# Layer 1 of a two-layer graph kernel: three gate buffers behind the read, quotients and statistics one batch later

### What does this kernel compute?

```python
def layer0(V, adj, w1, w2, w3, bias):
    return (adj == 1) @ (V @ w1) + (adj == 2) @ (V @ w2) + (adj == 3) @ (V @ w3) + bias

def layer1(X, adj, W, b, we1, be1, we2, be2):
    h = X @ W.T + b
    e = (h @ we1 + be1) + (h @ we2 + be2).T
    e = where(e >= 0, e, 0.01 * e)                  # leaky relu
    scores = where(adj > 0, e, -9e15)
    return softmax(scores, axis=1) @ h

x = layernorm(x + layer0(x, adj, ...))              # x: 8192 x 128 f32
x = layernorm(x + layer1(x, adj, ...))              # adj: 8192 x 8192 int32, of 0 and 1
```

### Which lines change?

Behind the read, from batch 51 on, the gates take three buffers in turn: the two of before and the bytes of y_turned, which is free once the last table is ready. ScalarE then waits for the batch that held the same buffer last (three before, by the list HELD) and no longer for the one two before. The spread bits keep their two buffers. The quotients, statistics, root, reciprocal and output of an ended group each come one batch later; the collect and the projection stay where they are. v2 gets a second buffer, so that the quotients wait for the output of the group two before, and the wait for the output of the group before moves to the reciprocal.

```diff
@@ -89,8 +89,13 @@
 
 PRIOR = [max([p for p in range(q) if SEGS[p][0] == SEGS[q][0]], default=None) for q in range(NQ)]
 ADDS = [q for q in range(NQ) if PRIOR[q] is not None]
-AFTER = 8
+AFTER = 9
 AGAIN = (K, K + 1, K + 2)
+
+ROOM = max(m for m in range(NB) if SLOTS[m] <= K + START) + 3
+GATE = [m % 2 if m < ROOM else (2, (ROOM - 2) % 2, (ROOM - 1) % 2)[(m - ROOM) % 3] for m in range(NB)]
+
+HELD = [max([p for p in range(m) if GATE[p] == GATE[m]], default=None) for m in range(NB)]
 NSLOT = SLOTS[-1] + 1
 assert NB == 128
 
@@ -145,9 +150,9 @@
         xr = [in_raw[:, 4096 * n:4096 * (n + 1)].bitcast(F32).rearrange("p (t d) -> p t d", d=D) for n in range(3)]
         xr_b = in_raw[:, 3 * 4096:].bitcast(F32).rearrange("p (t d) -> p t d", d=D)
         num = in_raw[:, 0:4 * GT * (D + 1)].bitcast(F32).rearrange("p (t d) -> p t d", d=D + 1)
-        v2, ob0, ob1 = [in_raw[:, 4096 + 2048 * n:4096 + 2048 * (n + 1)].bitcast(F32)
-                        .rearrange("p (t d) -> p t d", d=D) for n in range(3)]
-        out_sb = [ob0, ob1]
+        v2_0, v2_1, ob0, ob1 = [in_raw[:, 4096 + 2048 * n:4096 + 2048 * (n + 1)].bitcast(F32)
+                                .rearrange("p (t d) -> p t d", d=D) for n in range(4)]
+        v2, out_sb = [v2_0, v2_1], [ob0, ob1]
         parts = sb("part_in", [P, 2, GR], F32)
         part_in = [parts[:, n, :] for n in range(2)]
         x1_in = [U0[:, 2048 * (n + 2):2048 * (n + 3)].bitcast(F32).rearrange("p (t d) -> p t d", d=D)
@@ -220,6 +225,9 @@
         E0t, E1t = [e.rearrange("p (t c) -> p t c", t=GT) for e in (E0, E1)]
         y_high, y_low = ps[:, 4, :], ps[:, 5, :]
         y_high_t, y_low_t = [y.rearrange("p (t c) -> p t c", t=GT) for y in (y_high, y_low)]
+
+        gate_bufs = [GN[:, 0:4096], GN[:, 4096:8192],
+                     yT[:, :, :].rearrange("p h i -> p (h i)").bitcast(U8)]
 
         def half(k, h):
             n = 4096 * (2 * (k % 2) + h)
@@ -567,13 +575,10 @@
                 ge(e, s_l0, 2 * (k - 1) + h + 1)
                 spread(U0[:, 4096 * h:4096 * (h + 1)], bits_of(k // NCH, k % NCH), h).then_inc(s_u0, 1)
 
-            def slot_of(t, m):
-                return t[:, 4096 * (m % 2):4096 * (m % 2 + 1)]
-
             def masks(m):
                 q, g, c, _, _ = BATCH[m]
                 ge(e, s_bat, m - 1)
-                u, n = slot_of(UP, m), slot_of(GN, m)
+                u, n = UP[:, 4096 * (m % 2):4096 * (m % 2 + 1)], gate_bufs[GATE[m]]
                 spread(u, bits_of(g // 2, c), g % 2).then_inc(s_unp, 1)
                 u, n = u.bitcast(U16), n.bitcast(U16)
                 e.wait_ge(s_unp, m + 1)
@@ -690,16 +695,16 @@
                 e.reciprocal(rd[:, :], num[:, :, D]).then_inc(s_rd, 1)
                 e.wait_ge(s_rd, f + 1)
                 e.wait_ge(s_x1i[f % 2], 16 * (f // 2 + 1))
-                ge(e, s_out, f)
+                ge(e, s_out, f - 1)
                 for t in range(GT):
-                    ins = e.scalar_tensor_tensor(v2[:, t, :], num[:, t, 0:D], rd[:, t:t + 1], x1_in[f % 2][:, t, :],
+                    ins = e.scalar_tensor_tensor(v2[f % 2][:, t, :], num[:, t, 0:D], rd[:, t:t + 1], x1_in[f % 2][:, t, :],
                                                  ALU.mult, ALU.add)
                 ins.then_inc(s_v2, 1)
 
             def statistics2(f):
                 e.wait_ge(s_v2, f + 1)
                 for t in range(GT):
-                    ins = e.bn_stats(st2[:, t, :], v2[:, t, :])
+                    ins = e.bn_stats(st2[:, t, :], v2[f % 2][:, t, :])
                 ins.then_inc(s_st2, 1)
                 e.wait_ge(s_st2, f + 1)
                 for t in range(GT):
@@ -710,6 +715,7 @@
 
             def rs2_of(f):
                 e.wait_ge(s_sd2, f + 1)
+                ge(e, s_out, f)
                 e.reciprocal(rs2[:, :], sd2[:, :]).then_inc(s_rs2, 1)
                 e.wait_ge(s_rs2, f + 1)
                 e.scalar_tensor_tensor(nm2[:, :], mv2[:, :, 0], -1.0, rs2[:, :], ALU.mult, ALU.mult).then_inc(s_nm2, 1)
@@ -717,13 +723,13 @@
             def after(m):
                 for q in ended(m - 1):
                     collect(q)
-                for q in ended(m - 3):
+                for q in ended(m - 4):
                     if q >= LOWS:
                         quotients(q - LOWS)
-                for q in ended(m - 4):
+                for q in ended(m - 5):
                     if q >= LOWS:
                         statistics2(q - LOWS)
-                for q in ended(m - 6):
+                for q in ended(m - 7):
                     if q >= LOWS:
                         rs2_of(q - LOWS)
 
@@ -964,12 +970,15 @@
 
             def gates(m):
                 q, g, c, _, _ = BATCH[m]
-                ge(e, s_bat, m - 1)
+                if HELD[m] is not None:
+                    e.wait_ge(s_bat, HELD[m] + 1)
+                if GATE[m] == 2:
+                    e.wait_ge(s_lo, NS)
                 e.wait_ge(s_row[q % 2], 16 * (q // 2 + 1))
                 e.wait_ge(s_er, max(c, g // 2) + 1)
                 for j in range(JC):
-                    n = 4096 * (m % 2) + GR * j
-                    ins = e.activation(GN[:, n:n + GR].bitcast(I8), e1row[:, q % 2, :], ACT.Sign,
+                    n = GR * j
+                    ins = e.activation(gate_bufs[GATE[m]][:, n:n + GR].bitcast(I8), e1row[:, q % 2, :], ACT.Sign,
                                        bias=t2[:, JC * c + j:JC * c + j + 1])
                 ins.then_inc(s_gate, 1)
 
@@ -1036,17 +1045,17 @@
                 if f >= 2:
                     e.wait_ge(s_store[f % 2], 16 * (f // 2))
                 for t in range(GT):
-                    ins = e.activation(out_sb[f % 2][:, t, :], v2[:, t, :], ACT.Identity, bias=nm2[:, t:t + 1],
+                    ins = e.activation(out_sb[f % 2][:, t, :], v2[f % 2][:, t, :], ACT.Identity, bias=nm2[:, t:t + 1],
                                        scale=rs2[:, t:t + 1])
                 ins.then_inc(s_out, 1)
 
             def after(m):
                 for q in ended(m - 1):
                     a_c(q)
-                for q in ended(m - 5):
+                for q in ended(m - 6):
                     if q >= LOWS:
                         sd2_of(q - LOWS)
-                for q in ended(m - 7):
+                for q in ended(m - 8):
                     if q >= LOWS:
                         out_of(q - LOWS)
 
@@ -1180,9 +1189,10 @@
                     if q == 0:
                         e.wait_ge(s_setc, 1)
                 e.wait_ge(s_pos, m + 1)
+                both = UP[:, 4096 * (m % 2):4096 * (m % 2 + 1)], gate_bufs[GATE[m]]
                 for j in range(JC):
-                    n = 4096 * (m % 2) + GR * j
-                    for k, mask in enumerate((UP, GN)):
+                    n = GR * j
+                    for k, mask in enumerate(both):
                         for i in range(2):
                             ins = e.matmul(z_bank(q, k), tab[:, c, 2 * k + i, j, :], mask[:, n:n + GR].bitcast(F8A),
                                            start=first and j == 0 and i == 0, stop=final and j == JC - 1 and i == 1)
```

### Where does the old version spend its time?

The page is one execution under the profiler, slowest core; times in us unless marked ns, Lnnn a source line. Parts: engine busy times, 40 slices in busy tenths (PEclk is TensorE's granted clock), DMA queues, the critical chain, the costliest instruction groups (busy, mean ns, idle before and its releaser), DMA issues.

```text
span 1647.6 us, 19425 instructions
## 1 busy us (share of the span) xinstructions
PE 1435.8 (87%) x6934; PEld 666.6 (40%) x6934; DVE 1090.1 (66%) x2432; ACT 982.0 (60%) x1536; POOL 116.1 (7%) x154
## 2 busy tenths in 40 slices
PE   0766686798899999999999996999999998998996
PEld 0323233344344444444444442444444444444443
DVE  3566565777778777768768748476565766666563
ACT  2332613625646655555654658578778788788774
POOL 1110111110101011110111011000000000000000
PEclk9998898999999999999999998999999999999998
DMA  9999888896896887987987511000001000100100
GB/s 121 129 123 94 92 85 87 98 117 72 105 113 74 105 80 75 112 81 80 110 82 90 64 52 52 7 26 26 19 13 47 26 26 26 52 27 26 33 0 14
DMA packets 124164, 109.60 MB, mean 67 GB/s; under 512 B 4960, under 2 KB 115104, under 8 KB 124064
## 3 DMA queue, kind: packets, MB, share of 16 engines
q0 software_dynamic: 67584, 67.12, 45.1%
q1 hardware_dynamic: 56480, 41.20, 8.7%
HBM read 296.49 MB, written 13.14 MB: 188 GB/s over the span
## 4 chain that ended last, share of the span: by engine, by line
PE 47%; DVE 19%; ACT 18%; DMA 10%; issue 6%; SPq 0%; DVEq 0%; ACTq 0%
PE ps L1187 29%; PE ps L1146 14%; ACT neg_masks L972 13%; DMA edges<-x 6%; DVE neg_masks L581 3%; DMA e_row<-e_scratch 3%; DVE pos_masks L583 2%; DVE seen L543 2%; DVE adj_in L540 2%; PE ps L1155 2%; ACT packed_bf L957 2%; DVE edge_masks L562 1%; DMA e_scratch<-e_turned 1%; DVE adj_in L548 1%; DVE tables L644 1%
## 5 line engine op out<-in xcount | busy, mean ns | idle before, releaser
L972 ACT ACTIVATE neg_masks<-e_row,cols 128x512 int8<-128x512 f32 x1024 | 640.4, 708 | 184.1 <-PE ps L1187 138.0
L1187 PE MATMUL ps<-pos_masks,tables 128*128 128x512 fp8e4 x2048 | 616.0, 383 | 66.0 <-DVE pos_masks L583 58.3
L1187 PE MATMUL ps<-neg_masks,tables 128*128 128x512 fp8e4 x2048 | 615.4, 382 | 0.0
L1146 PE MATMUL ps<-edge_masks,tables 128*128 128x512 fp8e4 (+1 forms) x2048 | 468.3, 388 | 0.0
L1187 PEld LDWEIGHTS ps<-pos_masks,tables 128*128 128x128 f16 x2048 | 197.0, 98 | 323.4 <-issue 96.8
L581 DVE TENSOR_TENSOR neg_masks<-pos_masks,neg_masks 128x2048 uint16<-128x2048 uint16 x128 | 158.5, 1238 | 253.4 <-ACT neg_masks L972 252.0
L1187 PEld LDWEIGHTS ps<-neg_masks,tables 128*128 128x128 f16 x2048 | 201.7, 98 | 246.7 <-issue 8.7
L1146 PEld LDWEIGHTS ps<-edge_masks,tables 128*128 128x128 f16 x2048 | 202.7, 100 | 236.4 <-issue 19.3
L957 ACT ACTIVATE packed_bf<-packed 128x1024 bf16<-128x1024 uint8 x64 | 67.5, 1055 | 299.1 <-DVE packed L552 299.1
L562 DVE TENSOR_SCALAR edge_masks<-edges 128x512 uint16<-128x512 uint16 x512 | 114.7, 287 | 160.9 <-PE ps L1146 131.0
L583 DVE TENSOR_TENSOR pos_masks<-pos_masks,neg_masks 128x2048 uint16<-128x2048 uint16 x128 | 156.8, 1225 | 4.4
(11 more groups left out here) (116 smaller groups left out, 599.8 us busy)
## 6 DMA issues: line engine op xcount, KB each, us to landing
adj_in<-adj POOLq DMA_DIRECT2D x128, 512.0 KB, 11.9
e_row<-e_scratch SPq DMA_DIRECT2D x34, 256.0 KB, 4.6
part_scratch<-a_c_rows SPq DMA_DIRECT2D x18, 256.0 KB, 4.6
part_in<-part_scratch SPq DMA_DIRECT2D x18, 256.0 KB, 3.0
edges<-x SPq DMA_DIRECT2D x8, 512.0 KB, 11.8
x_rows<-x SPq DMA_DIRECT2D x8, 512.0 KB, 7.3
x_scratch<-x SPq DMA_DIRECT2D x8, 512.0 KB, 10.7
edge_masks<-x_scratch SPq DMA_DIRECT2D x16, 256.0 KB, 3.3
```

The lines of the kernel that those rows point to most:

```text
L972: ins = e.activation(GN[:, n:n + GR].bitcast(I8), e1row[:, q % 2, :], ACT.Sign, bias=t2[:, JC * c + j:JC * c + j + 1])
L1146: ins = e.matmul(ps[:, h, :], v_hl[:, i, JC * c + j, :], U0[:, n:n + GR].bitcast(kind), start=c == 0 and j == 0 and i == 0, stop=c == NCH ...
L1187: ins = e.matmul(z_bank(q, k), tab[:, c, 2 * k + i, j, :], mask[:, n:n + GR].bitcast(F8A), start=first and j == 0 and i == 0, stop=final a ...
```

### How fast was the old version?

| what | value |
|---|---|
| three runs | 1648.62, 1655.66, 1657.33 us (median 1655.66) |
| the profiled execution | 1649.26 us, span 1647.6 us |
| PE busy over the span | 1435.8 us (87%) |
| DVE, ACT busy over the span | 1090.1 us (66%), 982.0 us (60%) |
| 1200 to 1250 us | PE 48.54, DVE 32.26, ACT 36.52 us busy, granted clock 1.00 |
| 1350 to 1400 us | PE 45.10, DVE 31.68, ACT 42.74 us busy, granted clock 1.00 |
| eight gates of a batch (L972, ACT) | 5.01 us |
| bits spread (L562), AND (L581), XOR (L583) of a batch, DVE | 0.89, 1.23, 1.23 us |
| a group's collect, last two parts (L668, L671), DVE | 0.69, 0.69 us |
| a group's statistics behind the first part (L706, L709), DVE | 0.38, 0.17 us |
| a group's exponential with its table load, root with its table load, output (ACT) | 1.06 + 1.28, 0.20 + 1.28, 1.63 us |

### What was expected?

Behind the read TensorE was taken to set the pace, waiting for masks. Some 44 us removed, less 7 us and 2 us, gave net 35 us: from 1655.7 or 1649.3 us to 1618 us, between 1605 and 1637.

### Faster or slower?

New time over old: 0.9845, so faster.

| what | before | after |
|---|---|---|
| median of four runs | 1652.14 us | 1628.51 us (1624.06 to 1630.76) |
| ratio, 95% interval | | 0.9845 [0.9813, 0.9877] |
| the profiled execution, its span | 1647.6 us | 1627.6 us |
| PE busy over the span | 1435.8 us (87%) | 1437.8 us (88%) |
| behind the read (from batch 50's XOR to the end of the span) | 616.4 us | 588.6 us |

The kernel is 23.6 us faster by the medians; the two traces differ by 27.8 us in the stretch that the change touches (before, the XOR of batch 50 starts at 1031.2 us of 1647.6; after, at 1039.0 of 1627.6).

A forecast was written before the change was run, and what follows sets the result against it.

The forecast's parts named there:

- The loop of the gates: Behind the read, gates begin only when the batch two before is multiplied; opening this for 77 batches removes some 44 us.
- the quotients' wait for the projection: On VectorE behind the read: the quotients stop waiting for the projection, off the path, so no gain was counted.
- The collision on VectorE: In eight groups of four batches, statistics fall behind the next group's collect: 0.9 us each, 7 us lost.
- The missing term: ScalarE in a group of four: its own work, 20 + 5.5 us, was claimed to fit into 28.7 us.
- The first batches: The first batches behind the read, which keep two buffers, were claimed to lose 2 us.
- The way to slower: On VectorE, collect, statistics and exponents pile up: 16 groups give 53 us back, time 1665 us; chance of slower 0.03.

The follow-up runs named there:

- e1: Not a run but data in the kernel: its row for a later group is loaded through the DMA queue and read by ScalarE's gates; no time of its own.

### Why was the prediction right in direction and named too large a gain?

The forecast was 1618 us, between 1605 and 1637, from a gain of 35 us; measured were 1628.5 us and a gain of 23.6 us by the medians, 27.8 us by the traces in the stretch behind the read (from the XOR of batch 50 to the end). The time lies inside the range, 10.5 us above the value named. That it does is owed to the width of the range as well: a cost of 8.4 us was not in the sum.

- **The loop of the gates.** The forecast was that the waits of TensorE behind the read come from gates that may only start when the batch two before is multiplied, that a third buffer opens this loop, and that it is worth 44 us (34.2 us of named waits, about 10 us of drains at each batch). Right in mechanism and size: with the third buffer alone, every later step of a group in the batch where it stood before, the kernel took 1607.5 us against 1651.6 us before, 44 us less, and the stretch behind the read 572.4 us against 616.4 us. Of these 44.0 us TensorE's idle time gives 34.2 and its busy time 9.8, of which about 1 us is no gain of the buffer: the stretch begins within the matmuls of batch 49, and these ran at a higher granted clock than before (0.81 and 0.71 over the batch). **This is the main cause of the measured gain**; the later quotients and statistics bring none of it. With two gate buffers they made the kernel slower, 1688.3 us; with two gate buffers and the row load issued ahead of the store 13 us faster than before, 1641.1 us; and beside the third buffer they brought nothing even at best, with the row load and the statistics both out of the way. The forecast also had the quotients' wait for the projection off the path; so it was: with the third buffer alone VectorE stood 61.2 us for it, and TensorE waited for no mask.
- **The collision on VectorE.** The forecast was that in the eight groups of four batches the statistics fall behind the next group's collect and cost 0.9 us each, 7 us in all. Right: with the row load out of the way four batches took 29.48 us, with the statistics moved off the collect as well 28.52 us, and the stretch behind the read shrank by 7.4 us. In the full change as it was measured this cost is mostly hidden behind the larger one of the next point, and the two were only taken away in this order.
- **The missing term, the step that failed.** The forecast let ScalarE's own work in a group of four, 20 us of gates and 5.5 us of group work, fit into the 28.7 us that TensorE needs. That counted ScalarE's busy time, and not what it waits for. The later output delays the store, and in the DMA queue's program order the load of a later group's row of e1, which the gates read, stands behind that store. With four batches in a group the first gates that need the row come directly after the output, and ScalarE stands 5.5 us for it: 20.0 + 5.5 + 5.5 = 31.0 us, where the steady groups took 30.6 to 30.8 us and 28.5 us would do. With the row load issued ahead of the store the waits were gone, the full change took 1615.4 us instead of 1628.5 us, and the stretch behind the read 8.4 us less. This term makes the forecast of 35 us off into 28 us in the traces.
- **The first batches.** The forecast took 2 us off for the first batches behind the read, which keep two buffers. Not seen: the third buffer alone reached the full 44.0 us by the traces, about 43 us without the faster batch 49.
- **The sum.** 44.0 us for the third buffer, less 8.4 for the row load and 7.4 for the collision, leaves 28.2 us; the traces have 27.8 us. That is no independent check, as both costs are steps from the full change to a run that ends level with the third buffer alone (572.8 and 572.4 us); what it shows is that nothing else is left over. The medians have 23.6 us, and the two traced executions differ by 20.0 us as a whole. What is between them and 27.8 us lies ahead of batch 50, whose XOR started at 1031.2 us in the trace before, at 1039.0 us in the one after and anywhere from 1031.8 to 1038.2 us in the other six kernels, though the change orders nothing ahead of batch 50 differently. So most of it is scatter from trace to trace; with one trace of each kernel it was not settled further.
- **The way to slower** that the forecast named was a pile-up of collect, statistics and exponents on VectorE. The real one was close by and of another kind: with the output alone one batch late and the quotients at their old place the kernel took 1656.4 us, as slow as before (1653.9 us in that series). With groups of four batches the reciprocal then stands behind the next group's quotients in VectorE's order, and these wait for the projection; so ScalarE waited 3.8 us for its output and then 5.4 us for the row.

### What carries over to other kernels?

Here a buffer more in a loop of writer, second writer and reader was worth the sum of the last engine's waits in that stretch, its drains included, and this could be read from the trace to a few us; a part of it was lost again as soon as ScalarE's work and waits in a group came to more than TensorE's work (31.0 against 28.5 us). A step that is moved "one batch later, off the critical path" takes with it everything that stands behind it in any queue in program order: before it is moved, follow its output through the DMA queue to the next load and ask how many batches lie between it and that load's first reader, for the shortest group. Where two moves are made together, time each alone: here one brought 44 us and the other, which looked like housekeeping, took 16 to 21 us back.

### What did the runs show of the hardware?

TensorE's granted clock fell to its lower level (1.2 GHz, half of 2.4 GHz) around waits that are short beside the span. In the timeline after, TensorE waits 3.46 us, has two fast pairs of matmuls, and then eight matmuls at half the rate (pairs 0.85 us apart and not 0.43); from 1471.3 to 1474.7 us the granted clock was 0.51; over the wait itself and again from 1474.7 to 1480 us it was 1.00:

```profile
1470.42 0.59 PE L1197 MATMUL ps<-pos_masks,tables 128*128 128x512 fp8e4 x2 [3.46 <-DVE pos_masks L588]
1470.85 0.66 PE L1197 MATMUL ps<-y_turned,tables 128*128 128x512 fp8e4 x2
1471.30 1.06 PE L1197 MATMUL ps<-pos_masks,tables 128*128 128x512 fp8e4 x2
1472.15 1.06 PE L1197 MATMUL ps<-y_turned,tables 128*128 128x512 fp8e4 x2
1473.01 1.06 PE L1197 MATMUL ps<-pos_masks,tables 128*128 128x512 fp8e4 x2
1473.86 1.00 PE L1197 MATMUL ps<-y_turned,tables 128*128 128x512 fp8e4 x2
1474.69 0.60 PE L1197 MATMUL ps<-pos_masks,tables 128*128 128x512 fp8e4 x2
```

So this wait cost about 1.7 us more than its length. It lies in the one group of four that took 33.3 us, where its neighbours took 30.6 to 30.8 us. The seven waits of 1.7 us in the groups of four before show nothing of the kind: the granted clock was 1.00 over 1290 to 1520 us. In the run with the output alone late, which waits 4 to 6 us in a group, the granted clock was 0.89 over 1440 to 1500 us.

The length of the wait alone does not decide it. Ahead of batch 49 TensorE waited 3.13 us in the trace before, and its clock was 0.50 over the 3.6 us that followed; in the run with the output alone late it waited 3.49 us at the same place and the clock stayed at 1.00. The batch took 9.99 us in the first and 7.11 us in the second.

In the group of 33.3 us the row load also landed later, 5.8 us after its issue and not 3.8 us, so that the gates waited 7.47 us and not 5.5 us. The run with the output alone late has three such waits, 7.1 to 7.3 us, all behind 1440 us; why is open.
